# A two-layer graph network kernel: normalisation by node tiles in the first stage, sparse items split on other engines, counts in another stage

### What is the reference?

```python
edge_index = jnp.stack([src, dst])                   # 20000 edges, 1250 nodes, D = 1024
xn = _layernorm(x, axis=-1)
# sparse: W = zeros(1024, 1024).at[src, dst].add(edge_weight);  xn @ W.T + bias
# linear attention: q, k = elu(xn Wq) + 1, elu(xn Wk) + 1;  kv = k^T v;  (q kv / (q k_sum)) Wo + bo
x = x + _L0_gnn_ref(xn, edge_weight, L0_gnn_bias, edge_index) + _L0_mix_ref(xn[None], ...)[0]
x = x + _L0_ffn_ref(_layernorm(x, axis=-1)[None], L0_ffn_rhs)[0]
xn = _layernorm(x, axis=-1)
# L1_gnn adds up messages over all edges by a matrix of edge counts;
# L1_mix is attention with 256 random features for each of 16 heads
x = x + _L1_gnn_ref(xn, edge_index, ...) + _L1_mix_ref(xn[None], ...)[0]
x = x + _L1_ffn_ref(_layernorm(x, axis=-1)[None], ...)[0]
```

### Which lines change?

`prepare` and the first `layernorm` are gone. `linear_kv` loads x by tiles of 128 tokens (tokens on partitions, a new input `x_tok`), takes mean and spread per row on VectorE and ScalarE, normalises a tile, transposes it on TensorE, and ScalarE and VectorE write the high and low halves; the first key product of a tile follows its transposes. Zeroing of the weight matrices comes after GpSimd has split four items. The marks for the degrees are made beside later tiles, and the degree products stand in the last quarter. Edge sets are joined at five places of the first quarter and nine of each other one. In the sparse stage ScalarE rounds and VectorE subtracts, and no counts are issued there; 16 steps of the random-feature stage issue two counts.

```diff
-        def linear_kv(ed, *before):
+        def linear_kv(ed):
...
+            X_SLOTS = (7912, 8936, 5200, 6224, 2560, 3584)
+            GROUPS = ((0, 4), (4, 6), (6, 10))
+            LN_BANKS = (1, 4)
...
+            MARK_AT = {(1, 9): (0, 40), (1, 18): (40, 80), (2, 9): (80, 120), (2, 18): (120, 155), (3, 0): (155, ET)}
...
-            AT = (1, 3, 6, 8, 11, 13, 16, 18)
+            SET_AT = tuple((0, TT + j) for j in (0, 2, 5, 7, 9)) + \
+                tuple((i, j) for i in (1, 2, 3) for j in (1, 3, 6, 8, 11, 13, 15, 17, 19))
...
+                    halve(0)
+                    halve(1)
+                    halve(2)
+                    halve(3)
+                    pool.wait_ge(zero_in, 1)
                     for w in w_flat:
...
+                    turn(0)
+                    turn(1)
+                    pe.wait_ge(split, 2)
+                    for j in range(TT):
+                        bank_free(0, j, None)
+                        pe.wait_ge(x_low, j + 1)
+                        product_tile(0, j)
+                        if j + 2 < TT:
+                            turn(j + 2)
...
+                    for j in range(4):
+                        square(j)
+                    take_root(0)
+                    square(4)
+                    square(5)
+                    take_root(1)
+                    for j in range(TT):
+                        round_high(j)
+                        if 1 <= j <= 4:
+                            square(j + 5)
...
+                        if j >= 2:
+                            k_feature(0, j - 2)
...
+                    def average(j):
+                        dve.wait_ge(x_in[j % 6], 16 * (j // 6 + 1))
+                        link(dve.tensor_reduce(less_mean[:, j:j + 1], x_tile(j), AX.X, ALU.add))
+                        dve.tensor_scalar(less_mean[:, j:j + 1], less_mean[:, j:j + 1], -1.0 / D, None, ALU.mult).then_inc(averaged, 1)
+
+                    def spread_of(j):
+                        dve.wait_ge(squared, j + 1)
+                        dve.tensor_reduce(var[:, j:j + 1], squares(j), AX.X, ALU.add).then_inc(spread_in, 1)
...
+                    def normalise(j):
+                        dve.wait_ge(averaged, j + 1)
+                        dve.tensor_scalar(x_tile(j), x_tile(j), less_mean[:, j:j + 1], rstd[:, j:j + 1], ALU.add, ALU.mult)\
+                           .then_inc(normed, 1)
+
+                    def split_low(j):
+                        dve.wait_ge(x_high, j + 1)
+                        dve.tensor_tensor(rl[:, :, tokens(j)], turned_of(j), rh[:, :, tokens(j)].bitcast(F32), ALU.subtract)\
+                           .then_inc(x_low, 1)
...
+                    average(0)
+                    average(1)
+                    spread_of(0)
+                    average(2)
+                    spread_of(1)
+                    average(3)
+                    spread_of(2)
+                    spread_of(3)
+                    inverse_root(0)
+                    normalise(0)
+                    normalise(1)
+                    average(4)
+                    average(5)
+                    spread_of(4)
+                    spread_of(5)
+                    inverse_root(1)
+                    for j in range(TT):
+                        split_low(j)
+                        if 1 <= j <= 4:
+                            average(j + 5)
+                        if j + 2 < TT and j != 4:
+                            normalise(j + 2)
+                        if 1 <= j <= 4:
+                            spread_of(j + 5)
+                        if j == 4:
+                            inverse_root(2)
+                            normalise(6)
+                        if j >= 3:
+                            k_row(0, j - 3)
...
                     if split_here:
                         for n in range(0, count, 2):
                             for m in (n, n + 1):
-                                if n:
-                                    if m == n:
-                                        complete((n, n + 1), item_parts)
-                                    halve(m, m + 1, m - 1)
+                                if n and m == n:
+                                    complete((n, n + 1), item_parts)
                                 beside(pool, m)
...
+                        def round_items():
+
+                            for n in range(2, count):
+                                act.wait_ge(completed, n - 1)
+                                act.wait_ge(used, n + 1)
+                                act.copy(wh[:, n % SLOTS, :], raw[:, n % 2, :]).then_inc(cast, 1)
...
-                    if split_here:
+                    if item_parts:
+                        split_item(2)
+                        split_item(3)
+                        for n in range(count):
+                            evict(n // 4, n % 4)
+                            if n % 2 and n + 3 < count:
+                                split_item(n + 3)
+                                split_item(n + 4)
+                    elif split_here:
...
-        COUNT_SHARES = {"sparse": [2] * 8, "ffn8": [16] + [1] * 8, "vh": [3] * 16, "fa": [1] * 72}
+        COUNT_SHARES = {"sparse": [0] * 8, "ffn8": [16] + [1] * 8, "vh": [3] * 16, "fa": [2] * 16 + [1] * 56}
...
-            prepare(ed)
-            end_phase()
-            linear_kv(ed, layernorm("ln0", mean_made=True))
+            linear_kv(ed)
```

More of the change, by code:

```diff
@@ L195, in __init__ @@
                 self.keys_wide, self.weights_wide, self.same, self.product = wide[0:2], wide[2:4], wide[4], wide[5]
-                self.marks_low = plain[0:EP, at - 6 * SET * EP:at - 6 * SET * EP + ET * 16].bitcast(BF16)\
-                    .rearrange("p (t f) -> p t f", f=32)
+                first = at - 6 * SET * EP
+                self.tail = plain[0:EP, at:]
+                self.rows = plain[0:ERP, first + ET * 16:first + ET * 16 + 8 * EP]
             def load_set(self, eng, n):
@@ L219, in add_counts @@
                                             in_=self.count[:, t:t + 1], in_offset=None, compute_op=ALU.add).then_inc(c_added, 16)
[L221 to L325, removed]
@@ new lines, in tokens @@
+            def tokens(j):
+                return slice(P * j, P * j + P)
+            less_mean, var, rstd, std, t_col = (col[:, n, :] for n in (4, 5, 0, 1, 2))
+            deg, y, v, root = (col[:, n, :] for n in range(4))
+            x_in = [sem(f"{name}_x_slot{n}_in") for n in range(6)]
+            averaged, squared, spread_in = sem(name + "_x_mean"), sem(name + "_x_squared"), sem(name + "_x_spread")
+            var_in, std_in, normed = sem(name + "_x_var"), sem(name + "_x_std"), sem(name + "_x_normed")
@@ new lines, in linear_kv @@
+            turned, x_high, x_low = sem(name + "_x_turned"), sem(name + "_x_high"), sem(name + "_x_low")
+            flat = tmp[:, :, :].rearrange("p a b -> p (a b)")
+            marks_high = flat[0:EP, 0:ET * NDW // 2].bitcast(BF16).rearrange("p (t f) -> p t f", f=NDW)
+            at_small = ET * NDW // 2
+            small = [flat[0:EP, at_small + ET * n:at_small + ET * n + ET] for n in range(11)]
+            src_i, dst_i, high_i, src_tile_i, dst_tile_i = (z.bitcast(I32) for z in small[0:5])
@@ new lines, in linear_kv, with marks_of @@
+            srcf, dstf, lowf, highf, src_tile, dst_tile = small[5:11]
+            main_cols = 155
+            marks_low = (xres[0:EP, 7912:7912 + main_cols * 16].bitcast(BF16).rearrange("p (t f) -> p t f", f=32),
+                         ed.tail[:, 0:(ET - main_cols) * 16].bitcast(BF16).rearrange("p (t f) -> p t f", f=32))
+            def marks_of(lo, hi):
+                return marks_low[0][:, lo:hi, :] if hi <= main_cols else marks_low[1][:, lo - main_cols:hi - main_cols, :]
+            rows_i, rows_f = ed.rows[:, 0:4 * EP].bitcast(I32), ed.rows[:, 4 * EP:8 * EP]
@@ L606, in _, with load_x, load_item @@
                 def _(sp):
-                    for stage in before:
-                        stage.run("sync", sp)
-                    stream_load(sp, a["l0_kv"], 16, ITEM, raw_in, split, 4, then)
+                    def load_x(j):
+                        if j >= 6:
+                            sp.wait_ge(turned, j - 5)
+                        sp.dma_start(x_tile(j), a["x_tok"][j]).then_inc(x_in[j % 6], 16)
+                    def load_item(n):
+                        if n >= 2:
+                            sp.wait_ge(split, n - 1)
+                        source, q = (a["l0_kv"], n) if n < 16 else (a["l0_q"], n - 16)
+                        sp.dma_start(raw[:, n % 2, :], source[q]).then_inc(raw_in[n % 2], 16)
@@ new lines, in _ @@
+                    sp.dma_start(cst[:, :], a["consts"]).then_inc(consts_in, 16)
+                    load_x(0)
+                    load_x(1)
+                    load_x(2)
+                    load_x(3)
+                    load_item(0)
+                    load_item(1)
+                    load_x(4)
+                    load_x(5)
```

(171 more changed lines are left out.)

130 lines of the change are left out of this document (95 added, 35 removed).

### What did one profiled run look like?

How to read it: one execution, slowest core, us unless ns; L and a number is a source line. 1 busy time by engine, 2 the same in 40 slices (tenths; PEclk the granted TensorE clock), 3 DMA queues, 4 the chain that set the end, 5 groups by cost and what they waited for, 6 DMA issues and landing times. The chain is left out here.

```text
span 2696.4 us, 32643 instructions
## 1 busy us (share of the span) xinstructions
PE 2215.2 (82%) x12525; PEld 1954.7 (72%) x12525; DVE 1082.4 (40%) x1465; ACT 539.3 (20%) x883; POOL 1288.6 (48%) x748
## 2 busy tenths in 40 slices
PE   5799979789476355599999999997598985699997
PEld 4799968579475344599976666664498985689897
DVE  5676738631213884511124545554612104111111
ACT  1322213320100101200023333433201012122221
POOL 2377778442353436656648888888123200111121
PEclk7899989889787577699999999998799975799999
DMA  7455556596652011243137777777522138487963
GB/s 275 156 114 117 107 151 155 55 145 97 123 93 48 1 39 32 62 125 71 32 119 229 237 235 239 231 231 232 182 106 83 70 110 351 149 280 259 323 209 55
DMA packets 250348, 399.68 MB, mean 148 GB/s; under 512 B 145511, under 2 KB 169854, under 8 KB 243330
## 3 DMA queue, kind: packets, MB, share of 16 engines
q1 hardware_dynamic: 69458, 251.84, 26.6%
q0 software_dynamic: 148512, 58.56, 14.7%
q10 hardware_dynamic: 32272, 87.87, 11.2%
HBM read 247.96 MB, written 149.54 MB: 147 GB/s over the span
## 5 line engine op out<-in xcount | busy, mean ns | idle before, releaser
L76 PE MATMUL ps<-rh,wh 128*128 128x418 f32 x1344 | 503.9, 375 | 131.5 <-DVE rl L1163 72.0
L77 PE MATMUL ps<-rl,wh 128*128 128x418 f32 x1344 | 481.6, 358 | 0.0
L78 PE MATMUL ps<-rh,wl 128*128 128x418 f32 x1344 | 480.8, 358 | 0.0
L210 POOL DMA_INDIRECT w_flat<-edge_weights x160 | 330.6, 2066 | 224.0 <-DMA w_flat<-edge_weights 138.9
L218 POOL DMA_INDIRECT cnt_flat<-edge_counts x160 | 326.2, 2039 | 228.9 <-DMA cnt_flat<-edge_counts 190.9
L76 PEld LDWEIGHTS ps<-rh,wh 128*128 128x128 f32 x1344 | 259.2, 193 | 186.9 <-issue 121.1
L76 PE MATMUL ps<-wh,rh 128*128 128x256 f32 x1280 | 365.6, 286 | 32.2 <-POOL rl L556 20.8
L77 PE MATMUL ps<-wl,rh 128*128 128x256 f32 x1280 | 364.1, 284 | 0.0
L78 PE MATMUL ps<-wh,rl 128*128 128x256 f32 x1280 | 364.0, 284 | 0.0
L76 PEld LDWEIGHTS ps<-wh,rh 128*128 128x128 f32 x1280 | 245.3, 192 | 33.8 <-issue 21.1
L77 PEld LDWEIGHTS ps<-rl,wh 128*128 128x128 f32 x1344 | 260.8, 194 | 7.0 <-issue 3.4
(11 more groups left out here) (314 smaller groups left out, 3621.7 us busy)
## 6 DMA issues: line engine op xcount, KB each, us to landing
raw<-moe SPq DMA_DIRECT2D x64, 512.0 KB, 5.2
moe_hi<-wh SPq DMA_DIRECT2D x64, 512.0 KB, 2.6
moe_lo<-wl SPq DMA_DIRECT2D x64, 512.0 KB, 4.1
expert_high<-moe_hi SPq DMA_DIRECT2D x16, 1376.0 KB, 16.0
expert_low<-moe_lo SPq DMA_DIRECT2D x16, 1376.0 KB, 20.3
w_flat<-wl POOLq DMA_DIRECT2D x4, 4096.0 KB, 38.9
raw<-w_flat POOLq DMA_DIRECT2D x24, 512.0 KB, 5.6
expert_high<-moe_hi SPq DMA_DIRECT2D x8, 1536.0 KB, 25.2
```

The lines of the kernel that those rows point to most:

```text
L76: pe.matmul(out, lh, rh, start=first, stop=False)
L77: pe.matmul(out, lh, rl, start=False, stop=False)
L78: return pe.matmul(out, ll, rh, start=False, stop=last)
L210: pool.indirect_dma_start(out=w_flat[c][:, :], out_offset=bass.IndirectOffsetOnAxis(ap=self.w_index[:, t:t + 1], axis=0), in_=self.weight[ ...
```

### What were the times without the change?

| what | before |
|---|---|
| median of 3 runs | 2695.22 us |
| the profiled execution, and its span | 2698.24 us, 2696.4 us |
| busy in the span: PE, DVE, ACT, POOL | 82%, 40%, 20%, 48% |
| mean granted TensorE clock | 0.889 of full |
| PE's waits of 400 to 900 us for `rl` L1163 / for `wl` L994 on POOL | 64.8 / 29.5 us |
| random features, 1412 to 1476 us: PE busy, POOL busy | 61.10 us, 53.40 us of 64 |
| random features, 1476 to 1540 us: PE busy, POOL busy | 60.90 us, 53.87 us of 64 |

### Did it help?

The edit cost 1.5% of the run time.

After the change the median of 4 runs is 2739.22 us (2735.61 to 2744.33), against 2696.4 us for the kernel before (4 runs, 2693.1 to 2708.86). The ratio of the two is 1.0147, with a 95% interval of 1.012 to 1.0175. So the kernel is slower by about 1.5%. The profiled execution has a span of 2737.1 us, 40.7 us more than before.

A forecast was written before the change was run, and what follows sets the result against it. TensorE was said to hold most of the span, but to wait for others where the change acts. From 2695 us, -50 (first stage), -34 (sparse) and +60 (random features) gave 2671 us, range 2635 to 2702.

The forecast's parts named there:

- First stage, forecast -50 us: Normalisation and key products: starting products once four tiles have means and spreads gives about 50 us.
- less 0 to 10 us: First stage, later quarters: VectorE carries nine edge sets instead of eight, and the marks, taking 0 to 10 us back.
- 28 us was forecast for the first key product: First stage: the first key product can start at some 28 us instead of 90.34 us, row sums estimated at 1.2 us each.
- Sparse stage, forecast -34 us: Sparse stage: three pairs without GpSimd's rounding, splitting and counts, and the earlier first pair, give about 34 us.
- A pair of items was said to need 28 us: Sparse stage: a pair takes GpSimd 40.0 us, about 28 us without rounding, splitting and counts; TensorE needs 27 us.
- Random-feature stage, forecast +60 us: Random-feature stage: second counts in 16 steps wait in the open, so the stage grows by about 60 us.
- 80 us of lag: Random-feature stage: each second count in 16 steps waits 4 to 6 us for the first, about 80 us.
- 20 us that hide: Random-feature stage: GpSimd's few waits for TensorE and its lead at the end hide some 20 us.
- a way to end slower: Counts landing in 6.8 us each beside stores, with VectorE delaying the first stage: 2715 us or more; slower by over 1%: 0.09.

### Why was the prediction wrong?

**The main cause.** The kernel is slower because 16 of the 160 count transfers moved from the sparse stage into the random-feature stage, where GpSimd has no time for them. The old kernel with nothing but the new shares of counts took 2724.22 us against 2677.52 us (ratio 1.0184). The changed kernel with the old shares took 2674.32 us against 2677.11 us (ratio 0.9986). A count may only go out when the one before has landed, so the second of two in one step waits about 4.6 us in the open. The 16 doubled steps took 204.3 us instead of 114.9 us, and the stage grew from 545.0 to 621.8 us. There GpSimd was already busy 53.4 of 64 us for a head pair, and nearly all the rest was waits for counts; it waited for TensorE only 0.6 to 1.5 us in most pairs. So what was added to it came out as time of the stage, but for 14.5 us of lead at its end. In the sparse stage the same 16 counts had cost 28 to 30 us.

**First stage, forecast -50 us, measured -3.4 us: the step that failed.** The forecast let the gain of an earlier start reach the end of the stage, less 0 to 10 us. It had only TensorE's and VectorE's work in it, and put ScalarE's waits and the end of GpSimd's list at nothing. It was wrong in three places.

- The start: 28 us was forecast for the first key product, and it came at 41.77 us. VectorE waited until 17.20 us for the edge inputs, which its program wants ahead of the first tile's mean, and took its first row sum at 20.81 us. No run took this wait away.
- The middle: the copies of products out of PSUM on ScalarE stand in its program behind waits for the joins of edge sets on VectorE, since ScalarE also issues the loads of these sets. Ahead of the key-value sums TensorE waited 28.7 us for them (2.5 us before). With the set loads issued by the sync engine, those waits were 2.8 us and TensorE was done by 330 us instead of 349 us.
- The end: GpSimd issues 84 additions of edge weights one after another, which takes 225 us, and they start at 131.6 us (136.2 us before). The earlier start of TensorE did not move that: the first joins, which give the additions their indices, were ready at 130.6 us, and the zeroed matrices at 131.6 us. With the set loads moved away from ScalarE but the additions kept, the stage still ended at 354.0 us, though TensorE had finished some 25 us earlier. With the additions left out alone it ended at 352.3 us, and with both changes at 327.0 us. Each of these three is a single run.

The profile of before had a sign of it: TensorE waited 14.0 us at the start of the next stage, with GpSimd busy to 360.2 us. The end of the additions, not that of the products, was the term to forecast: their start moved by 4.6 us, their end by 3.6 us (from 360.2 to 356.6 us) and the stage by 3.4 us.

**Sparse stage, forecast -34 us, measured -36.8 us: right.** A pair of items was said to need 28 us and takes 26.6 us (40.2 us before). What the forecast did not tell apart is who brings it: the counts taken away are worth 28 to 30 us, the split on ScalarE and VectorE 7 to 9 us.

**Random-feature stage, forecast +60 us, measured +76.8 us: the mechanism right, the lag sized too small.** The forecast was 80 us of lag (4 to 6 us for each second count), less 20 us that hide in GpSimd's waits for TensorE and in its lead at the end. The 16 doubled steps grew from 114.9 to 204.3 us, by 89.5 us, although a wait of 4.6 us for TensorE that they held before was gone: some 94 us of lag, 5.9 us for each second count. What hid was about as forecast, 19 us: these 4.6 us, and 14.5 us of lead, for the last count used to be issued 20.1 us ahead of the end of the stage, and now 5.6 us. The steps behind the doubled ones took 386.7 us before and 386.9 us after, so nothing hid in them. With the second counts spread over all steps the stage was still 63.9 us longer than before (a single run).

**The sum.** -50 - 34 + 60 gave -24 us; with the measured stages it is -3.4 - 36.8 + 76.8, and +4.1 us for all the others, +40.7 us. Of the 65 us between the two, 47 us are the first stage and 17 us the random features. The forecast named a way to end slower, at 2715 us or more, with two of the right parts: long landings of counts and a first stage delayed by VectorE. It gave a slowdown of over 1% a chance of 0.09, and GpSimd's additions were not part of it.

### What carries over to other kernels?

A stage with a barrier at its end is as long as its longest engine. So before a gain on one engine is written into a sum, look up when each of the others finishes its list, and what lets the list begin: 84 small transfers that one engine issues were as hard a floor as the matmuls. A transfer that must wait for the one before costs little where other work of its engine covers the landing, and most of a landing where two stand side by side (5.6 us here, for a second count that went out 6.6 us after the first). An engine that waits for the critical one about 1 us a round has no room, whatever its busy share says (53.4 of 64 us here); and a wait put ahead of a copy out of PSUM, in the program of the engine that does both, can become a wait of the matmuls.

### What did the runs show of the hardware?

A count transfer (125 elements added to DRAM through indices) lands in 3.7 us as a median in the node-major stage of the kernel before, and in 6.0 us in its random-feature stage, where loads and stores of 512 KB run beside it and the DMA engines are busy 72% of the time instead of 27%. The Trainium skill, page "DMA: Bandwidth & Descriptors", section "Queues, rings and completion order", says that each DMA engine takes turns between its queues packet by packet; the longer landing beside other queues agrees with that (6.0 against 3.7 us), though no run changed the other queues alone. The same page, section "Anatomy of one DMA", puts the fixed cost of a transfer issued by GpSimd at about 2.0 us. No count in these stages landed in under 3.5 us, so here the measured figure decides.

Zeroing four matrices of 4 MB from one row of 1 KB held GpSimd for 43.7 us ahead of its fourth issue, and the last matrix landed at 131 us. With rows of 4 KB, in the kernel before, all four issues came between 35.8 and 39.6 us. Whether the row length alone makes that difference was not tried.
